# Gates in PSUM, earlier row loads, a reordered sort and expert sums on TensorE in a graph-attention tower

## The edit

- Sort: the upper half of each phase goes first, and the copy by ScalarE waits for three quarters of a phase's turns instead of all; half stages of the early sort stand between the small table operations of VectorE, and three more stages are done before step 0.
- Step 22: the loads of the stored own rows come before the next step's image loads on the queue of SyncE.
- From step 23: ScalarE writes the gates back into their PSUM banks, VectorE reads them there, and TensorE waits for the product before it uses a bank again. The recurrence's rate is also read from PSUM.
- Edge chunks: 15 of 128, then 96 and 32; the scans stand after other steps and pairs.
- End: five node batches instead of four, with waits on landed groups; the gate function sums the experts before it scales. VectorE only multiplies a half by its gates; TensorE adds the four experts and the residual with five identity matmuls, and ScalarE copies the sum out.

```diff
-SCHUNKS = COLS // SC
+SIZES = [SC] * (COLS // SC - 1) + [96, 32]
+SCHUNKS = len(SIZES)
+FROM = [sum(SIZES[:k]) for k in range(SCHUNKS)]
+assert sum(SIZES) == COLS
...
-NODE_BATCHES = [(0, 40), (40, 80), (80, 112), (112, 128)]
-NB = 40
+NODE_BATCHES = [(0, 24), (24, 56), (56, 88), (88, 112), (112, 128)]
+NB = 32
...
+PSUM_FROM = GRAPH_STEPS + 4
+EARLY_STEPS = 17
+SCAN_AFTER_STEP = {31: 0, 37: 1, 43: 2, 49: 3, 54: 4, 59: 5}
+SCAN_AFTER_PAIR = {0: 6, 8: 7, 20: 8, 31: 9, 41: 10}
...
+        def gate_of(s, t):
+            return bank(1 + t % 3)[:, 0:CHUNK] if s >= PSUM_FROM else gate[t % 3]
...
-                if s + SLOTS < NSTEP:
-                    sp.wait_ge(S["prod_done"], TILES * (s + 1))
-                    load_rows(s + SLOTS)
-                search_moves(s)
                 if j is not None and 0 < j < GRAPH_STEPS:
                     load_own(j - 1)
                 if j == GRAPH_STEPS - 1:
                     load_own(j)
                     sp.sem_inc(S["rows_ready"], 1)
+                if s + SLOTS < NSTEP:
+                    sp.wait_ge(S["prod_done"], TILES * (s + 1))
+                    load_rows(s + SLOTS)
+                search_moves(s)
...
+            def node_group(n, j):
+
+                half = j // GROUP % 2
+                if j % GROUP == 0:
+                    of = n if j - 2 * GROUP >= NODE_BATCHES[n][0] else n - 1
+                    if of >= 0:
+                        pool.wait_ge(nrows[of % 2][half], node_count(of, half, j - GROUP))
+                return nrows[n % 2][half]
...
-                    phase, back, half = n // 4, n // 2 % 2, n % 2
-                    pe.wait_ge(S["sorted_part"], n // 4 * 2 + half + 1) if not back else \
-                        pe.wait_ge(S["half_turned"], n // 4 * 2 + half + 1)
+                    phase, back, half = n // 4, n // 2 % 2, 1 - n % 2
+                    pe.wait_ge(S["half_turned"] if back else S["sorted_part"], n // 4 * 2 + n % 2 + 1)
...
-                wait(pe, S["gate_done"], TILES * s + 2 * i - 1)
+                wait(pe, S["prod_done"] if s >= PSUM_FROM else S["gate_done"], TILES * s + 2 * i - 1)
...
+            for hidx in range(2 * GRAPH_PAIRS):
+                k, z = OUT_PAIRS + hidx // 2, hidx % 2
+                o = bank(1 + hidx % 4)[:, 0:FF * CH]
+                pe.wait_ge(S["halves_gated"], hidx + 1)
+                if z == 0:
+                    pe.wait_ge(ff[k % 2], 32 * (OUT_PAIRS // 2) + 16 * ((k - OUT_PAIRS) // 2 + 1))
+                wait(pe, S["halves_out"], hidx - 3)
+                for ee in range(EXPERTS):
+                    mm(o, ident[:, :], yb[hidx % 3][:, :, ee, :], start=ee == 0, stop=False)
+                mm(o, ident[:, :], hr[k % 2][:, z, :, :], start=False, stop=True).then_inc(S["halves_summed"], 1)
...
-                    for h in range(2):
+                    for n, h in enumerate((1, 0)):
                         size = 2 ** (phase + 1)
                         cols = slice(h * HALF, (h + 1) * HALF)
-                        act.wait_ge(S["turned"], 4 * phase + h + 1)
+                        act.wait_ge(S["turned"], 4 * phase + n + 1)
                         a(keys[turn_source(phase, 0)][:, cols].rearrange("p (m b) -> p m b", b=size)[:, :, size // 2:size],
                           bank(0, 4)[:, cols].rearrange("p (m b) -> p m b", b=size)[:, :, size // 2:size], ACT.Copy)\
                             .then_inc(S["upper_copied"], 1)
-                    act.wait_ge(S["turned"], 4 * phase + 4)
+                    act.wait_ge(S["turned"], 4 * phase + 3)
...
-                    wait(act, S["prod_done"], TILES * s + t - 2)
-                    a(gate[t % 3], bank(1 + t % 3)[:, 0:CHUNK], ACT.Sigmoid, bias=tb2[:, t // 2:t // 2 + 1])\
+                    if s < PSUM_FROM:
+                        wait(act, S["prod_done"], TILES * s + t - 2)
+                    a(gate_of(s, t), bank(1 + t % 3)[:, 0:CHUNK], ACT.Sigmoid, bias=tb2[:, t // 2:t // 2 + 1])\
...
+                for hidx in range(j0 // FF, j1 // FF):
+                    k, z = OUT_PAIRS + hidx // 2, hidx % 2
+                    act.wait_ge(S["halves_summed"], hidx + 1)
+                    if z == 0:
+                        act.wait_ge(ost[k % 2], 16 * (k // 2))
+                    a(yo[k % 2][:, z, :, :].rearrange("p j c -> p (j c)"), bank(1 + hidx % 4)[:, 0:FF * CH], ACT.Copy)\
+                        .then_inc(S["halves_out"], 1)
...
-                for h in range(2):
+                for h in (1, 0):
...
+            def sort_piece():
+
+                size, mirrored = early_stages[staged[0]]
+                cols = COLS // 2
+                exchange(keys[cur[0]], keys[1 - cur[0]], size, piece[0] * cols, cols, mirrored)
+                piece[0] += 1
+                if piece[0] == 2:
+                    piece[0] = 0
                     cur[0] = 1 - cur[0]
                     staged[0] += 1
...
-                seq(lambda: v.tensor_tensor(p_(6), p_(1), p_(5), ALU.mult),
-                    lambda: v.tensor_scalar(p_(6), p_(6), -1.0, None, ALU.mult))
+                v.tensor_tensor(p_(6), p_(1), p_(5), ALU.mult)
+                sort_piece()
...
-                seq(lambda: v.tensor_tensor(p_(6), p_(6), p_(5), ALU.mult),
-                    lambda: v.tensor_tensor(p_(5), p_(5), p_(4), ALU.mult),
-                    lambda: v.tensor_scalar(p_(5), p_(5), 2.0, None, ALU.mult),
-                    lambda: v.tensor_tensor(p_(4), p_(4), p_(4), ALU.mult),
-                    lambda: v.tensor_tensor(p_(4), p_(4), p_(6), ALU.add))
+                sort_piece()
+                v.tensor_tensor(p_(6), p_(6), p_(5), ALU.mult)
+                v.scalar_tensor_tensor(out=p_(5), in0=p_(5), scalar=2.0, in1=p_(4), op0=ALU.mult, op1=ALU.mult)
+                sort_piece()
+                v.tensor_tensor(p_(4), p_(4), p_(4), ALU.mult)
+                sort_piece()
+                v.tensor_tensor(p_(4), p_(4), p_(6), ALU.add)
...
+                    dve.wait_ge(S["turned"], 4 * phase + 4)
...
+                    v.tensor_tensor(r3(prod[:, t, :]), tap_view(s, t), r3(gate_of(s, t)), ALU.mult)\
...
+            rate_ps = bank(7)[:, CHUNK:CHUNK + 1]
+
+            def scan_states(j, z, rate):
                 image, c = LANES[z][j]
                 init = carry_of(j, z) if c else start
                 for n in range(2):
                     f = fin[2 * z + n]
-                    v.tensor_tensor_scan(f, p_(3).broadcast_to([P, CHUNK]), f, init[:, n:n + 1], ALU.mult, ALU.add)
-
+                    v.tensor_tensor_scan(f, rate.broadcast_to([P, CHUNK]), f, init[:, n:n + 1], ALU.mult, ALU.add)
+
+            sort_stages(3)
...
+                if s == PSUM_FROM:
+                    v.tensor_copy(rate_ps, p_(3))
+                if j1 is not None and s >= PSUM_FROM:
+                    v.drain()
+                    for z in range(2):
+                        scan_states(j1, z, rate_ps)
...
+                v.tensor_tensor(T, T, bc(gam), ALU.mult)
+                v.tensor_copy(A3, base[:, :].unsqueeze(1).broadcast_to([P, K, EXPERTS]))
+                v.drain()
+                v.tensor_reduce(A2, T.rearrange("p k (h e) -> p k e h", h=HEADS), AX.X, ALU.add)
+                v.drain()
                 dve.wait_ge(S["g_std"], n + 1)
-                seq(lambda: v.tensor_tensor(T, T, R.unsqueeze(2).broadcast_to([P, K, HE]), ALU.mult),
-                    lambda: v.tensor_tensor(T, T, bc(gam), ALU.mult),
-                    lambda: v.tensor_tensor(T, T, bc(bet), ALU.add),
-                    lambda: v.tensor_tensor(A2, T[:, :, 0:4], T[:, :, 4:8], ALU.add),
-                    lambda: v.tensor_tensor(A2, A2, T[:, :, 8:12], ALU.add),
-                    lambda: v.tensor_tensor(A2, A2, T[:, :, 12:16], ALU.add),
-                    lambda: v.tensor_copy(A3, base[:, :].unsqueeze(1).broadcast_to([P, K, EXPERTS])))
+                seq(lambda: v.tensor_tensor(A2, A2, R.unsqueeze(2).broadcast_to([P, K, EXPERTS]), ALU.mult),
+                    lambda: v.tensor_tensor(A2, A2, betsum[:, :].unsqueeze(1).broadcast_to([P, K, EXPERTS]), ALU.add))
...
-                    combine(OUT_PAIRS + hidx // 2, hidx % 2, yback[hidx % 4],
-                            g1[:, hidx * FF:(hidx + 1) * FF, :].rearrange("p j e -> p (j e)"), S["yb_read"])
+                    wait(dve, S["halves_summed"], hidx - 2)
+                    gates_z = g1[:, hidx * FF:(hidx + 1) * FF, :].rearrange("p j e -> p (j e)")
+                    v.tensor_tensor(yb[hidx % 3].rearrange("p j e c -> p (j e) c"),
+                                    yback[hidx % 4].rearrange("p (n c) -> p n c", c=CH),
+                                    gates_z.unsqueeze(2).broadcast_to([P, FF * EXPERTS, CH]), ALU.mult)
+                    v.drain()
+                    v.nop().then_inc(S["halves_gated"], 1)
+                    v.nop().then_inc(S["yb_read"], 1)
...
```

More of the change, by code:

```diff
@@ L91, with gathered @@
 SC = 128
-SCHUNKS = COLS // SC
+SIZES = [SC] * (COLS // SC - 1) + [96, 32]
+SCHUNKS = len(SIZES)
```

(87 more changed lines are left out.)

76 lines of the change are left out of this document (41 added, 35 removed).

## What the kernel has to compute

```python
def _L0_tok_ref(x, W1, b1, W2, b2, W3, b3):           # x: (16, 64, 56, 56)
    t = _unfold3x3(x)                                 # (16, 3136, 576)
    h1 = relu(einsum('bld,dc->blc', t, W1) + b1)
    s = sigmoid(einsum('blc,cd->bld', h1, W2) + b2)   # the gates
    return einsum('bld,dc->blc', t * s, W3) + b3
def _L0_attn_ref(...):                                # a linear recurrence over 3137 tokens
    _, xs = associative_scan(_binary_op, (M_el, F))
    return (xs[:, P:] @ C_c.T).real + D * u
def _forward(x, edge_index, ...):                     # 262144 edges + loops, destinations among 16384 nodes
    h = (x_flat @ W_gat).reshape(M, HEADS, NUM_EXPERTS)
    e = leaky_relu(a_src[src] + a_dst[dst], negative_slope=0.2)
    e_max = segment_max(e, dst); ee = exp(e - e_max[dst]); denom = segment_sum(ee, dst)
    msg = h[src] * (ee / (denom[dst] + 1e-16))[:, :, None]
    agg = segment_sum(msg, dst).reshape(M, HEADS * NUM_EXPERTS) + b_gat
    scores = _layernorm(agg, ln_gamma, ln_beta).reshape(M, HEADS, NUM_EXPERTS).mean(1)
    topk_s, topk_i = top_k(scores, 2); w = softmax(topk_s)
    for ei in range(4):
        g = where(topk_i == ei, w, 0.0).sum(-1)
        out = out + g[..., None] * (gelu(x @ W1[ei] + b1[ei]) @ W2[ei] + b2[ei])
    return out
h = tok(x); h = concat([cls_tok, h], axis=1)
h = h + attn(layernorm(h)); h = h + ffn(layernorm(h))
```

## Baseline

| | before |
|---|---|
| profiled execution | 4087.99 us, span 4086.2 us |
| busy | PE 44%, DVE 56%, ACT 28%, POOL 62% |
| chain that ended last | POOL 52%, issue 18%, DVE 10%, PE 10% |

### One profiled run, no edit

One profiled execution on the slowest core, in us unless ns is written; L12 is line 12 of the kernel. 1 busy time (PEld: TensorE's weight loads), 2 busy tenths in 40 slices (PEclk: granted clock), 3 DMA queues, 4 the chain that ended last, 5 costly groups with the idle time before them and its releaser, 6 DMA issues.

```text
span 4086.2 us, 27660 instructions
## 1 busy us (share of the span) xinstructions
PE 1789.1 (44%) x7311; PEld 766.6 (19%) x7311; DVE 2288.9 (56%) x3931; ACT 1161.1 (28%) x1699; POOL 2536.0 (62%) x2473
## 2 busy tenths in 40 slices
PE   2501118989997965859205673462652000000000
PEld 1101113333332322323102231221321000000000
DVE  7898887888888886868464543252021020220268
ACT  1200004656554643535104442342542000000000
POOL 1000007648677777777777777777777777777473
PEclk9755559999998988979557896786876555555555
DMA  5200004544544543533332231231332110111034
GB/s 115 41 0 0 0 10 80 94 77 86 92 82 94 94 83 62 100 66 60 52 28 74 59 88 46 55 78 48 100 92 69 28 27 10 28 35 15 22 86 147
DMA packets 651776, 247.81 MB, mean 61 GB/s; under 512 B 552244, under 2 KB 632420, under 8 KB 649188
## 3 DMA queue, kind: packets, MB, share of 16 engines
q1 hardware_dynamic: 573700, 216.76, 23.0%
q0 software_dynamic: 77920, 29.29, 6.0%
HBM read 152.68 MB, written 91.71 MB: 60 GB/s over the span
## 4 chain that ended last, share of the span: by engine, by line
POOL 52%; issue 18%; DVE 10%; PE 10%; DVEq 6%; DMA 2%; ACT 1%; SPq 0%; POOLq 0%; ACTq 0%
POOL ring L746 50%; DVE res L1234 5%; DVEq L1236 5%; POOL ring L760 2%; DMA ring<-table,src_i 2%; PE ps L843 2%; PE ps L833 2%; PE ps L858 1%; PE ps L884 1%; DVEq L1710 1%; PE ps L892 1%; PE ps L835 0%; PE ps L863 0%; PE ps L906 0%; PE ps L927 0%
## 5 line engine op out<-in xcount | busy, mean ns | idle before, releaser
L746 POOL DMA_INDIRECT ring<-table,src_i x2048 | 2088.8, 1020 | 655.1 <-issue 645.2
L1516 DVE TENSOR_TENSOR_SCAN ad<-ns,cad,raw 128x128 f32<-128x128 f32 x64 | 26.0, 466 | 1089.3 <-DMA ring<-table,src_i 997.2
L712 POOL DMA_INDIRECT ring<-keys_d,place x128 | 144.4, 1128 | 649.6 <-DVEq L1191 609.6
L947 PE MATMUL ps<-arena 64*128 64x512 f32 x800 | 224.5, 684 | 532.5 <-ACT arena L1129 278.2
L1049 ACT ACTIVATE arena<-ps,tb 128x448 f32<-128x448 f32 x504 | 296.1, 632 | 248.9 <-PE ps L843 149.3
L1054 ACT ACTIVATE ex<-ex 128x1024 f32<-128x1024 f32 x16 | 16.9, 1056 | 1163.5 <-DVE ex L1532 1163.5
L1560 DVE TENSOR_TENSOR arena<-arena 128x448 f32<-128x448 f32 x504 | 292.2, 618 | 91.5 <-ACT arena L1049 90.8
L994 PE MATMUL ps<-ident,ends 128*20 128x128 f32 x6 | 1.5, 418 | 744.8 <-DVEq L1736 744.8
L843 PE MATMUL ps<-arena,w 64*128 64x448 f32 x896 | 242.6, 620 | 131.2 <-ACT arena L1043 111.5
L1129 ACT ACTIVATE arena<-ps,arena 128x1024 f32<-128x1024 f32 x200 | 213.6, 1116 | 127.1 <-PE ps L947 126.8
L723 POOL DMA_INDIRECT adst_d<-res,place x128 | 152.5, 1191 | 105.3 <-DVEq L1497 54.3
(11 more groups left out here) (332 smaller groups left out, 3437.4 us busy)
## 6 DMA issues: line engine op xcount, KB each, us to landing
arena<-in_x SPq DMA_DIRECT2D x304, 110.0 KB
ring<-table,src_i POOLq DMA_INDIRECT x2048
partial<-res SPq DMA_DIRECT2D x16, 1536.0 KB, 6.0
arena<-in_x SPq DMA_DIRECT2D x160, 140.0 KB
outputs_d<-arena SPq DMA_DIRECT2D x32, 512.0 KB
arena<-outputs_d SPq DMA_DIRECT2D x32, 512.0 KB, 4.3
arena<-xnT SPq DMA_DIRECT2D x100, 128.0 KB, 3.3
arena<-h_tok SPq DMA_DIRECT2D x50, 256.0 KB
```

The lines of the kernel that those rows point to most:

```text
L746: g.indirect_dma_start(out=ring[k % 2][:, j - k * SC, :], out_offset=None, in_=table[0:GRAPH_NODES, :], in_offset=off(ap=src_i[:, j:j + 1] ...
L947: m = mm(hid[ee % 2][:, z * NT:(z + 1) * NT], fw1[lower_upper(z), ee, :], xf[q][lower_upper(z), :], start=True, stop=True)
```

## On the chip

The kernel now needs 2.8% less time.

The changed kernel takes 3972.41 us (median of 8 runs, 3968.81 to 3981.35), the kernel before 4090.67 us (8 runs, 4086.85 to 4095.63): ratio 0.9715, 95% interval 0.9704 to 0.9726, 118 us less. The profiled execution after took 3974.71 us, its span is 3972.9 us.

A forecast was written before the change was run, and what follows sets the result against it. The prediction took GpSimd's chain of 2048 edge gathers, with a serial tail, to bound the kernel. Start 23, rate 45 and tail 60 sum to 128 us, 4089 to about 3960 us, range 3910 to 4020.

The forecast's parts named there:

- the start: Before the first edge gather: upper half first, half stages in drain gaps and own rows ahead of image loads, together 23 us.
- the rate of the gathers: Token-stage gathers: VectorE's SBUF traffic seems to slow GpSimd; one operand in PSUM gains 45 us, at most 75.
- the tail: After the last edge gather: smaller last scan and store, sums leaving VectorE and an earlier first node batch gain 60 us.
- The danger named: Bank-reuse waits stretch steps from 21 to 30 us; GpSimd stalls about 50 us in six chunks, about 4260 us; slower 0.03.
- the sort and the half stages: Start: upper half first hides about 8 of VectorE's 21.9 us wait for ScalarE; half stages fill drain gaps, 5 us.
- the own rows: Step 22: own rows ahead of the image loads remove about 10 of the 11.1 us wait.
- The scan and store of 32 columns instead of 128: Between last gather and repair, GpSimd idle 31.5 us: should cost about 14 us, gaining 17 less 4 for another chunk border.
- 49 us of sums: Tail, where VectorE works almost alone: sums of 0.69 and twice about 0.43 us per half leave it, over 32 halves.
- an earlier first batch: Tail: the first node batch starts 16 rows earlier, a gain of 20 us.
- 20 us of costs: Tail: five batches, TensorE's ten or more microseconds of waits at a low clock and the halves' read-back return about 20 us.

## Review

### Why the prediction was right, and which terms were off

The forecast was 3960 us (3910 to 4020), made of 23 us at the start, 45 us in the rate of the gathers and 60 us in the tail. Measured were 3972.41 us against 4090.67. The total was right in part by luck: two of its terms were off in opposite directions.

**The main cause is the place of two operands.** GpSimd's 2048 edge gathers set the end. A gather takes 0.945 us when VectorE does nothing; in the kernel before it took 1.322 us under a recurrence scan and 1.148 us under a gate product, instructions with both inputs in SBUF. With one input in PSUM it takes 0.953 and 0.969 us. The busy time of all the gathers fell from 2088.8 to 2019.6 us. With both operands put back into SBUF and every wait of the change kept, the kernel took 4031.4 us, 59 us more, and the gathers were busy for 2085.1 us again, though its steps were as long (27.3 us) and its DMA traffic as large as in the changed kernel. With the old waits too it took 4044.7 us, 72 of the 118 us. With the rate alone in SBUF it took 3999.7 us. In the kernel before, a gather that began while such an instruction ran ended 0.75 us after a scan's end, or 0.82 us after a product's end, with a spread of 0.02 us and however much of the instruction was left: it waits for VectorE to finish. The Trainium skill has the rule, in the page "SBUF — State Buffer", section "SBUF: two separate sides": VectorE and GpSimd share a pair of SBUF ports, and a VectorE instruction with two SBUF inputs contends for it with a GpSimd instruction that reads SBUF. These runs agree on when there is contention. The page also says that whichever starts first keeps the pair for its whole instruction and that the other blocks completely. The fixed times from VectorE's end to the gather's end agree; a gather under a scan of 1.13 us grew by only 0.38 us on average because it began somewhere in the middle of one.

**Rate, forecast 45 us: right in kind, too small.** "At most 75, I take 45" took the whole stretching from the gathers' busy time in the token stage against the expert stage (1.08 and 0.96 us, by the rows 78 us over 680 gathers) and left 30 us of it to VectorE's other instructions. Against an undisturbed gather (0.945 us) the first 640 gathers of the kernel before lost 100 us, and 31 us in the changed kernel. The gathers' busy time fell by 69 us; the wait and the scatters named below took 18 us of it back, so that 51 us were left between the first gather and the last.

**What the rate gave was partly taken back by the steps.** The danger named, that a bank may be used again only after the product, came true in part: steps grew from 21.2 to 27.2 us (30 were feared). It was little danger to the end, because the token stage ends at 2110 us, long before GpSimd's last gather at 3723 us; the change had also moved the scans of the finished chunks to earlier steps (37, 43, 49 and 54 instead of 38, 44, 50 and 56). It cost one wait of 10.8 us, ahead of the sixth chunk, whose buffer comes free with the scan of the fourth, instead of about 50 us in each of six chunks.

**Start, forecast 23 us: about right, with a limit that was missed.** The node search's first gather began 15.3 us earlier (607.6 instead of 622.9 us, and 602.8 to 608.2 in the experiments; forecast 13 for the sort and the half stages), and the own rows brought the first edge gather forward by another 10 us (forecast 10). The first gather began 34.6 us earlier; some 7 us of that are six scatters that moved behind the first chunk and were paid for there. But with the image loads first again, the first gather started 10.2 us later and the last one no later: GpSimd then waited only 0.6 us for the scan that is bound to a step, so that scan had taken the gain back, at least in the profiled execution. By time the run was inconclusive (3979.25 us, interval overlapping).

**Tail, forecast 60 us: wrong, it gained 27.** The scan and store of 32 columns instead of 128 brought the node gathers 14.6 us nearer to the last edge gather (from 40.1 us after it to 25.5; forecast 13). The forecast added to that 49 us of sums that leave VectorE and 20 us for an earlier first batch, less 20 us of costs. The step that failed is the 49 us of sums as a gain: with the sums back on VectorE the kernel took 3972.2 us, so moving them was worth nothing. The node gathers, about 1.35 us each, pace the first batches whoever sums; TensorE took 4.1 us for the first half (512 nodes) of a batch after a pause and 2.2 us for the next, against the 1.5 us of sums that VectorE had shed per half; and ScalarE's exponentials of the next batch stand behind its copies of the last. From the first node gather (at 3748.8 us with the sums on TensorE, 3744.8 with them on VectorE, 3849.4 before) to the end pass 224 us with either engine, and 237 us before: what the tail gained there, some 12 us, is left for the batches and the shorter gate function, which weren't tried alone. TensorE's matmuls themselves cost 12 us: with one per half instead of five, which leaves out three experts and the residual, 3960.5 us. What VectorE then still waited for TensorE, 13.6 us, stands in the trace where TensorE's next load of residual rows had been issued late; no run tried that load earlier. The errors nearly cancelled: start and rate together gave 86 us where 68 were forecast, the tail 27 where 60 were.

### What to carry to other kernels

Where GpSimd's indirect DMAs set the time, look at what VectorE does during them: if a gather grows under instructions with two SBUF inputs, putting one input into PSUM can remove it at no cost to VectorE, and a neighbour's operand is then the bottleneck's lever. Test a move of work to another engine against the wait that ends last in that stage: 49 us taken off VectorE were worth nothing, because rows, TensorE and ScalarE ended the same waits as late.

### What the runs showed of the hardware that was not expected

- A single rate per partition, broadcast from SBUF, counts as an input in SBUF, although it is one element: under such scans GpSimd's gathers took 1.301 us, with the rate in PSUM 0.953 us. VectorE gains nothing itself: a scan has a median of 1.124 us with the rate in PSUM and 1.128 to 1.136 us before, a product 616 instead of 618 ns.
- TensorE is slow in bursts after a pause, because its granted clock has fallen in it. In the second node batch, after 28 us of idling, the five f32 matmuls of the first half took 4.1 us (from 3842.93 to 3847.03), and ScalarE's copy of the second half followed that of the first by 2.2 us (3847.06 and 3849.22 us). The granted clock was 1.00 (2.4 GHz) when the pause began and 0.50 (1.2 GHz) from 3819.0 to 3846.3 us, where the recorded pieces of these matmuls took 0.634 us each; from there to 3870 us it was 1.00, and the same pieces took 0.379 us. Kernel after, the matmuls and then two windows (busy us and count of PE, PEld, DVE, ACT and POOL, PEclk, DMA share, GB/s):

```profile
3842.93 3.66 PE L1042 MATMUL ps<-arena,ident 128*128 128x256 f32 x8 [28.14 <-DVEq L1905]
...
3846.43 0.60 PE L1043 MATMUL ps<-arena,ident 128*128 128x256 f32 x2
...
3846.86 1.89 PE L1042 MATMUL ps<-arena,ident 128*128 128x256 f32 x8
```

```profile
3842.93:3846.30 3.37, 3.37 (x8) 2.74 (x9) 2.45 (x2) 0.00 (x0) 2.76 (x3) 0.50 0.60 171
3847.00:3870.00 23.00, 15.68 (x71) 12.73 (x69) 7.82 (x11) 3.49 (x9) 18.28 (x16) 1.00 0.75 254
```
